# Three feed-forward stages as one pipeline of 16 chunks, fed by a reordered output projection

## The chip, the cores and the metric

The kernel runs on one core of a Trainium2 chip. The metric is the time on the device in microseconds, the median of several runs. PE is TensorE (with PEld, its weight loads), DVE VectorE, ACT ScalarE, POOL GpSimd and SP SyncE, which issues most of the DMAs.

## The reference

A conditioned transformer block over x of 2 x 2048 x 512 in float32, followed by three more blocks. Cut to what matters here:

```python
x1 = x + ctx @ Wo + bo                              # end of the attention, 16 heads of 32
h  = layernorm(x1, eps=1e-5) * g2 + beta2
x2 = x1 + gelu2(h @ W1 + b1) @ W2 + b2              # 512 -> 2048 -> 512, gelu2(x) = x*sigmoid(1.702x)
for b in range(2):                                  # one of 8 experts by batch element, e = index[b]
    y = gelu(x2[b] @ Wi[e] + bi[e]) @ Wo[e] + bo[e] + x2[b]
    x3[b] = layernorm(y, eps=1e-12) * gamma[e] + beta[e]
# then a gate from the mean of x3 over the rows, a low-rank response, an adapter by domain, a layernorm
```

## The kernel before

`program` runs stages one after the other, each in a `Kit` of its own, whose end clears its semaphores and holds all engines at a barrier: `prepare`, `project` (q, k, v), `attend`, `out_proj`, `ffn` three times (tags fa, fb0, fb1), `finish`. Between stages rows go through scratch tensors in DRAM (ctx, x1, x2, x3).

Every float32 product is made of three matmuls of `mm3` (lines 125 to 127): each operand is split in a high part (a copy to fp32r) and a low part (value less high part), and high x high, high x low and low x high are summed in PSUM.

`out_proj` works on 32 tiles of 128 rows, loaded and stored by chunks of 512 rows (1 MB each for ctx, x0 and x1). For tile u ACT widens the inverse softmax sums (line 912), PE turns them into `spread` (890), DVE multiplies them with the context (933, `normalise`), ACT makes the high part (924) and DVE the low part (938), then PE runs 12 matmuls, and DVE adds bo to x0 (953) and the product (961). On DVE the order in iteration u is: normalise(u + 1), low(u), x0 + bo of u, sum of u - 1; on PE: matmuls of u, then transposes of u + 2.

`ffn` works on chunks of 512 rows, 8 in fa (all rows, the first feed-forward) and 4 in each of fb0 and fb1 (one batch element each, with its expert's weights). At its start it loads b1, b2, gain, beta and two chunks of x on SP's queue, then the weights by quarters of 1 MB, w1 and w2 in turn, through two raw buffers (`raw`, which are y and hn or wide); ACT copies each to its high part (1171) and DVE subtracts for the low part (1233). The first quarters come ahead of the first matmul, the others in the first chunk. For a chunk the 16 blocks f of the hidden width run as a pipeline: PE `up` group f (12 matmuls), then `down` group f - 1 (12 matmuls); ACT the activation (1182); DVE the split of the activation (1246 high, 1248 low) in two buffers a. After f = 15 PE turns the next chunk's rows (1133) beside the last two down groups, with ACT's and DVE's high and low parts (1176, 1238). At a chunk's end DVE adds b2 to the PSUM sums (1271) and then x (1274), over all 2048 elements at once, into a buffer y. fa normalises its input first (stats 173, 1212 to 1227), at f = 8 and 9 of the chunk before; fb normalises its output, of chunk n at f = 1 to 3 of chunk n + 1, and POOL multiplies by gain and adds beta (1091, 1095) and adds y to a running sum `wide` (1101), folded at the end into `total` (1104, 1106). During fa POOL runs a Gram-Schmidt loop, four steps per chunk, each with a square root on ACT (1188) and a reciprocal on DVE (1253, 1255).

Loops of more than four chunks are hardware loops of two chunks (`sweep`); all waits are semaphores, and each engine runs its list in order.

Of the kernel before, what the change touches and what calls it, by code (L numbers as in the profile page):

```python
# [21 lines left out]
ALU = mybir.AluOpType  # L22
ACT = mybir.ActivationFunctionType
F32 = mybir.dt.float32
# [510 lines left out]
def attend(nc, d, s, ident, wo, sums, batches, seq, dim, heads):  # L535
# [23 lines left out]
    ctx_v = s["ctx"].rearrange("g p (t m) -> g t p m", m=P)  # L559
# [5 lines left out]
    with Kit(nc) as k:  # L565
# [39 lines left out]
        with nc.Block() as block:  # L605
            @block.sync
            def _(sp):
# [28 lines left out]
                def store_ctx(it):  # L636
                    sp.wait_ge(ctx_ready.sem, ctx_ready.at(it * HG + HG - 1))
                    sp.dma_start(ctx_v[it // NT, it % NT], ctxT[:, it % 2]).then_inc(ctx_out[it % 2].sem, 16)
# [190 lines left out]
def out_proj(nc, d, s, ident, wo, sums, batches, seq, dim, heads):  # L829
# [6 lines left out]
    NCB = seq // CH  # L836
    n_chunks = batches * NCB
    n_tiles = n_chunks * TPC
    DEEP = 4
    ctx_v = s["ctx"].rearrange("(b g) p (n m) -> b n p g m", b=batches, m=CH)  # L840
    x0_v = s["x0"].rearrange("(n t p) c -> n p t c", p=P, t=TPC)
    x1_v = s["x1"].rearrange("(n t p) c -> n p t c", p=P, t=TPC)
    with Kit(nc) as k:
        bo = k.sb("bo", [P, dim])
        inv = k.sb("inv", [P, sums.shape[1]])
        ctx = k.sb("ctx_in", [P, 2, NG, CH])
        x0 = k.sb("x0_in", [P, 2, TPC, dim])
        x1 = k.sb("x1_sb", [P, 2, TPC, dim])
        wide = k.sb("wide_o", [P, 4, KT, P])
        normal = k.sb("normal_o", [P, 2, KT, P])  # L850
        cT = [[k.sb(f"cT{j}{h}", [P, KT, P], F32R) for h in ("hi", "lo")] for j in range(DEEP)]
        inv_v = inv[:].rearrange("p (b g t h) -> p b g t h", b=batches, g=NG, h=HG)
        spread = k.ps("spread_o", [P, 2, KT, P])
        out = k.ps("out_o", [P, 4, dim])
        bo_in = k.sem("bo_in")
        ctx_in, x0_in = [k.count(f"ctx_in{j}", unit=16) for j in range(2)], [k.count(f"x0_in{j}", unit=16) for j in range(2)]
        inv_ready = k.sem("inv_ready")
        wide_ready = k.count("wide_ready")
        spread_done, normal_ready = k.count("spread_done"), k.count("normal_ready")
        hi_ready, lo_ready = k.count("hi_ready_o"), k.count("lo_ready_o")  # L860
        out_done, x1_ready = k.count("out_done"), k.count("x1_ready")
        x1_out = [k.count(f"x1_out{j}", unit=16) for j in range(2)]
        with nc.Block() as block:
            @block.sync
            def _(sp):
                for n in range(n_chunks):
                    if n >= 2:
                        sp.wait_ge(normal_ready.sem, normal_ready.at((n - 1) * TPC - 1))
                    sp.dma_start(ctx[:, n % 2], ctx_v[n // NCB, n % NCB]).then_inc(ctx_in[n % 2].sem, 16)
                    if n == 0:  # L870
                        sp.dma_start(bo[:], d["L0_cond_bo"].partition_broadcast(P)).then_inc(bo_in, 16)
                    if n >= 2:
                        sp.wait_ge(x1_ready.sem, x1_ready.at((n - 1) * TPC - 1))
                    sp.dma_start(x0[:, n % 2], x0_v[n]).then_inc(x0_in[n % 2].sem, 16)
                    if n >= 2:
                        sp.dma_start(x1_v[n - 2], x1[:, n % 2]).then_inc(x1_out[n % 2].sem, 16)
                for n in range(n_chunks - 2, n_chunks):
                    sp.wait_ge(x1_ready.sem, x1_ready.at((n + 1) * TPC - 1))
                    sp.dma_start(x1_v[n], x1[:, n % 2]).then_inc(x1_out[n % 2].sem, 16)
                for j in range(2):  # L880
                    sp.wait_ge(x1_out[j].sem, x1_out[j].at(n_chunks // 2 - 1))

            @block.tensor
            def _(pe):
                def spread_inv(u):
                    pe.wait_ge(wide_ready.sem, wide_ready.at(u))
                    if u >= 2:
# [960 lines left out]
```

## Time and profile before

| | |
|---|---|
| median of 3 runs | 4508.95 us (4500.1 to 4510.39) |
| the profiled execution | 4501.8 us |
| its span, first to last instruction | 4500.3 us |
| PE busy | 4079.4 us, 91% |
| DVE, ACT, POOL busy | 2895.8, 2269.0, 2228.7 us |
| DMA | 896.7 MB, mean 199 GB/s |

The span is some 1.5 us short of the profiled execution's time. Stages follow one another: attention ends at 2537 us, the output projection at 2701, fa at 3491, fb0 at 3896, fb1 at 4315.5, and `finish` takes the rest. A row of the timeline reads: start and length in us, engine, line, operation, output <- inputs, count, and in brackets the idle time of the engine just before and what ended it. Matmuls are pipelined, so that lengths of neighbours overlap; a step's cost is better read from the starts.

### The profile page before, as it was taken

How to read it: one execution, taken by the hardware profiler on the slowest of the kernel's cores; microseconds unless marked ns; L12 is line 12 of the kernel's file. 1: busy time of each engine (PE TensorE's matmuls, PEld its weight loads, DVE VectorE, ACT ScalarE, POOL GpSimd, SP SyncE). 2: the span in 40 equal slices, each digit the busy share in tenths (PEclk: the TensorE clock that was granted, in tenths of full speed). 3: DMA queues.
4: the chain of work that ended last, by engine and by line, in shares of the span. 5: the costliest groups of instructions: out<-in, count | busy, mean ns of one | idle time of the engine just before them, and what ended most of it. 6: DMA issues, size and time to landing. Idle time of an engine off the chain costs nothing. (4 is left out here: it accounts for less than half of the span.)

```text
span 4500.3 us, 90179 instructions
## 1 busy us (share of the span) xinstructions
PE 4079.4 (91%) x35796; PEld 3243.5 (72%) x35860; DVE 2895.8 (64%) x3724; ACT 2269.0 (50%) x3292; POOL 2228.7 (50%) x940
## 2 busy tenths in 40 slices
PE   3996999999999999999999876999999799699967
PEld 2775777777777777777777655877878677577753
DVE  3564788888888888888888655343342344344436
ACT  1111788888888888878888523222222211031113
POOL 0111888988988888898898302222222011102105
PEclk7998999999999999999999997999999899899978
DMA  3878999999999899989988443010000300110031
GB/s 115 299 277 267 347 339 330 335 331 328 347 335 338 310 332 327 348 316 334 342 316 313 165 140 116 19 37 20 19 19 10 110 19 19 54 66 26 22 107 75
DMA packets 314731, 896.74 MB, mean 199 GB/s; under 512 B 40388, under 2 KB 139716, under 8 KB 244868
## 3 DMA queue, kind: packets, MB, share of 16 engines
q1 hardware_dynamic: 300772, 849.95, 53.8%
q0 software_dynamic: 11808, 43.91, 2.7%
q8 instruction: 119, 1.95, 0.2%
q14 instruction: 112, 0.92, 0.1%
q10 hardware_dynamic: 1920, 0.01, 0.0%
HBM read 776.31 MB, written 109.05 MB: 197 GB/s over the span
## 5 line engine op out<-in xcount | busy, mean ns | idle before, releaser
L671 POOL TENSOR_TENSOR scores<-scores,mask 128x2048 f32<-128x2048 f32 x448 | 1827.7, 4120 | 291.3 <-DMA scores<-in_fside_Bx16xSxS 291.2
L772 DVE CUSTOM_DVE_ANT_0 scores<-ps_s,scores 128x2048 f32<-128x2048 f32 x512 | 1173.4, 2292 | 270.4 <-PE ps_s L686 141.9
L696 PE MATMUL ps_t<-ident,scores 128*128 128x128 f32 x8192 | 1119.4, 280 | 1.9 <-DVE probsT L779 1.8
L696 PEld LDWEIGHTS ps_t<-ident,scores 128*128 128x128 f32 x8192 | 886.0, 141 | 242.1 <-DVE probsT L779 128.5
L798 ACT ACTIVATE scores<-scores,neg_top 128x2048 f32<-128x2048 f32 x512 | 1026.5, 2005 | 42.7 <-DVE neg_top L772 33.2
L779 DVE COPY probsT<-ps_t 128x512 f32<-128x512 f32 x1024 | 694.1, 688 | 8.7 <-PE ps_t L696 7.6
L686 PE MATMUL ps_s<-keys,queries 128*128 128x512 f32 x2048 | 650.4, 435 | 45.5 <-DMA keys<-scratch_k 21.7
L805 ACT ACTIVATE probsT<-ps_t 128x512 f32<-128x512 f32 x1024 | 551.5, 589 | 59.0 <-PE ps_t L696 51.2
L730 PE MATMUL ps_pv<-probsT,values 128*32 128x128 f32 x16384 | 557.1, 276 | 0.9 <-DVE probsT L779 0.9
L730 PEld LDWEIGHTS ps_pv<-probsT,values 128*32 128x32 f32 x16384 | 419.4, 109 | 87.4 <-issue 86.6
L686 PEld LDWEIGHTS ps_s<-keys,queries 128*128 128x128 f32 x2048 | 356.9, 192 | 86.4 <-issue 38.1
L1182 ACT ACTIVATE fb_act<-fb_up,fb_b 128x512 f32<-128x512 f32 x128 | 88.3, 690 | 576.9 <-PE fb_up L127 576.9
L1182 ACT ACTIVATE fa_act<-fa_up,fa_b 128x512 f32<-128x512 f32 x128 | 88.3, 690 | 493.5 <-PE fa_up L127 493.3
L813 ACT ACTIVATE ctxT<-ps_pv 32x128 f32<-32x128 f32 x512 | 137.1, 268 | 274.9 <-PE ps_pv L730 270.9
L1091 POOL TENSOR_TENSOR fb_y<-fb_y,fb_gain 128x2048 f32<-128x2048 f32 x6 | 27.6, 4601 | 427.4 <-DVE fb_y L1220 427.4
L125 PE MATMUL fb_up<-fb_xThi,fb_w1hi 128*128 128x512 f32 x512 | 201.0, 393 | 10.0 <-issue 10.0
L125 PE MATMUL fa_up<-fa_xThi,fa_w1hi 128*128 128x512 f32 x512 | 200.5, 392 | 4.9 <-issue 4.9
L126 PE MATMUL fb_up<-fb_xTlo,fb_w1hi 128*128 128x512 f32 x512 | 200.7, 392 | 0.0
L127 PE MATMUL fb_up<-fb_xThi,fb_w1lo 128*128 128x512 f32 x512 | 200.3, 391 | 0.0
L126 PE MATMUL fa_up<-fa_xTlo,fa_w1hi 128*128 128x512 f32 x512 | 200.2, 391 | 0.0
L127 PE MATMUL fa_up<-fa_xThi,fa_w1lo 128*128 128x512 f32 x512 | 200.1, 391 | 0.0
L1246 DVE CAST fb_a1hi<-fb_act 128x512 fp32r<-128x512 f32 x64 | 53.6, 838 | 201.2 <-ACT fb_act L1182 201.2
(360 smaller groups left out, 5689.6 us busy)
## 6 DMA issues: line engine op xcount, KB each, us to landing
scores<-in_fside_Bx16xSxS SPq DMA_DIRECT2D x512, 1024.0 KB, 7.2
mask<-scratch_mask SPq DMA_DIRECT2D x128, 512.0 KB, 8.6
queries<-scratch_q SPq DMA_DIRECT2D x512, 64.0 KB, 3.6
keys<-scratch_k SPq DMA_DIRECT2D x128, 256.0 KB, 7.6
mask_rows<-in_mask_Bx1xSxS_bk POOLq DMA_DIRECT2D x8, 2048.0 KB, 10.7
scratch_mask<-mask_rows POOLq DMA_DIRECT2D x32, 512.0 KB, 5.9
xin<-in_x POOLq DMA_DIRECT2D x8, 1024.0 KB, 13.0
scratch_x<-xm SPq DMA_DIRECT2D x8, 1024.0 KB, 9.5
```

Source lines behind the costliest of these rows:

```text
L125: pe.matmul(out, a[0], b[0], start=start, stop=False)
L126: pe.matmul(out, a[0], b[1], start=False, stop=False)
L127: return pe.matmul(out, a[1], b[0], start=False, stop=stop)
L671: pool.tensor_tensor(scores[:, n % SLOTS], scores[:, n % SLOTS], mask[:, it % 2], ALU.add).then_inc(masked.sem, 1)
L686: last = pe.matmul(ps_s[:, c * MM:(c + 1) * MM], queries[j][:, h, :], keys[gp][h][:, c * MM:(c + 1) * MM], start=True, stop=s != PE_MASKED)
L696: last = pe.transpose(ps_t[:, bank, i * P:(i + 1) * P], scores[:, slot, kt * P:(kt + 1) * P], ident[:])
L730: last = pe.matmul(ps_pv[h * HD:(h + 1) * HD, 0:P], values[:, buf, kt, h * HD:(h + 1) * HD], probsT[:, unit(m, c), i, :], start=(kt == 0), ...
L772: dve.tensor_tensor_reduce(out=part, in0=ps_s[:], in1=part, scale=-1.0, scalar=-LOW, op0=ALU.add, op1=ALU.min, accum_out=neg_top[:, n % HG ...
L779: dve.tensor_copy(probsT[:, unit(n, c)], ps_t[:, bank].rearrange("p (i m) -> p i m", m=P)).then_inc(moved_dve.sem, 1)
L798: act.activation(part, part, ACT.Exp, bias=neg_top[:, n % HG:n % HG + 1], scale=-1.0, accum_out=sums[:, n:n + 1])\
L805: act.activation(probsT[:, unit(n, c)], ps_t[:, c].rearrange("p (i m) -> p i m", m=P), ACT.Copy).then_inc(moved_act.sem, 1)
L1182: act.activation(act_out[:, f % 2], up[:, f % 2], ACT.Gelu_apprx_sigmoid if first else ACT.Gelu, bias=b1[:, f:f + 1]).then_inc(act_ready.s ...
```

## The change

- **Output projection.** It works tile by tile in its loads and stores as well: ctx lies in scratch by tiles of 128 rows, ctx, x0 and x1 move in 256 KB transfers, three tiles ahead. `spread` has four PSUM buffers instead of two, the split context cT two instead of four. DVE's order in iteration u is now normalise(u + 2), low(u + 1), [a weight piece], sum of u; ACT makes the high part of u + 1. POOL adds bo to x0. The sum overwrites x0's buffer.
- **First weights.** Beside it, every fourth tile, SP loads a quarter of W1 or W2 of the first feed-forward (eight of 1 MB, one raw buffer), ACT copies the high part and DVE makes the low part.
- **One feed-forward pipeline.** `ffn` is called once and runs 16 chunks, unrolled: 8 of phase 0 and 4 of each expert. PE's list has no break at a phase. The down group follows its up group by two (LAG 2), with three buffers a. The weights of the next expert replace those in use, quarter by quarter, from f = 4 of the last chunk of a phase to f = 3 of the next: ACT issues the load after activation f, and after f + 1 waits for it and copies the high part; DVE then makes the low part.
- **Sums.** b2 is added to x at f = 13; at the chunk's end four sums of 512 elements, each when its tile's last matmul ends, go into x itself, and there is no y. x of chunk n + 2 is loaded when this buffer has been stored (and, for experts, added to the total).
- **Totals.** POOL adds the four tiles of a chunk to `total` of 512 elements directly.

```diff
@@ out_proj: SP, PE and DVE (ACT: high(u + 1), widen(u + 3), at u % every == 2 the high part of a piece)
+                for u in range(3):
+                    load(u)
+                for u in range(n_tiles):
+                    if u % every == 0:
+                        piece = u // every
+                        if piece >= 1:
+                            sp.wait_ge(w_lo.sem, w_lo.at(piece - 1))
+                        sp.dma_start(raw_pcn, raw_view(piece)).then_inc(raw_in.sem, 16)
+                    if u + 3 < n_tiles:
+                        load(u + 3)
+                    sp.wait_ge(x1_ready.sem, x1_ready.at(u))
+                    sp.dma_start(x1_v[u], x[:, u % ROWS]).then_inc(x1_out[u % ROWS].sem, 16)
...
+                    pool.tensor_tensor(x[:, u % ROWS], x[:, u % ROWS], bo[:], ALU.add).then_inc(biased.sem, 1)
...
-                    if u + 2 < n_tiles:
-                        spread_inv(u + 2)
+                    if u + 3 < n_tiles:
+                        spread_inv(u + 3)
...
+                for u in range(n_tiles):
+                    if u + 2 < n_tiles:
+                        normalise(u + 2)
                     if u + 1 < n_tiles:
-                        normalise(u + 1)
...
+                        low(u + 1)
+                    if u % every == 3:
+                        dve.wait_ge(w_hi.sem, w_hi.at(u // every))
+                        dve.tensor_tensor(part_of(u // every, 1), raw_pcn, part_of(u // every, 0).bitcast(F32), ALU.subtract)\
+                           .then_inc(w_lo.sem, 1)
+                    dve.wait_ge(biased.sem, biased.at(u))
+                    dve.wait_ge(out_done.sem, out_done.at(u))
+                    dve.tensor_tensor(x[:, u % ROWS], out[:, u % OUT, :], x[:, u % ROWS], ALU.add).then_inc(x1_ready.sem, 1)
@@ ffn: weights of the next phase
+                g = (n - (v - 1)) * FT + f
+                for q in range(NQ):
+                    for i in range(2):
+                        if g == 4 * q + 5 + 2 * i:
+                            yield "split", ph, q, i, (ph - 1) * 2 * NQ + 2 * q + i
+                        if g == 4 * q + 4 + 2 * i:
+                            yield "load", ph, q, i, (ph - 1) * 2 * NQ + 2 * q + i
@@ ffn: SP's start
+                e = [None] + [read_index(sp, (experts[b], E)) for b in range(batches)]
...
+                load(0)
+                rows(0)
+                bias_col(0)
+                load(1)
+                bias_row(0)
+                bias_col(1)
@@ ffn: PE
                     for f in range(FT):
...
+                        rise(n, f)
+                        if f >= LAG:
+                            down(n, f - LAG)
+                        if f == FT - 1:
+                            break
+                    for t in range(TPC):
+                        if n + 1 < n_all:
+                            turn(n + 1, t)
                         if t == 1:
                             down(n, FT - 2)
                     down(n, FT - 1)
@@ ffn: ACT, after activation f
+                        for what, to, q, j, piece in pieces(n, f):
+                            if what == "load":
+                                if piece >= 1:
+                                    act.wait_ge(w_lo.sem, w_lo.at(piece - 1))
+                                act.dma_start(hn[:].rearrange("p t c -> p (t c)").rearrange("p (c n) -> p c n", c=KT),
+                                              raw_view(to, q, j, e[to])).then_inc(raw_in.sem, 16)
+                            else:
+                                act.wait_ge(raw_in.sem, raw_in.at(piece))
...
+                act.wait_ge(b1_in, 32)
+                root(0)
@@ ffn: DVE, at f = 13 and at a chunk's end
+                            dve.tensor_tensor(x[:, n % 2], x[:, n % 2], b2[:].unsqueeze(1).broadcast_to([P, TPC, dim]), ALU.add)\
+                               .then_inc(biased.sem, 1)
...
-                    dve.tensor_tensor(y[:], out[:], b2[:].unsqueeze(1).broadcast_to([P, TPC, dim]), ALU.add)\
-                       .then_inc(sums_read.sem, 1)
                     dve.drain()
-                    dve.tensor_tensor(y[:], y[:], x[:, j], ALU.add).then_inc(taken.sem, 1)
...
+                    for t in range(TPC):
+                        dve.wait_ge(tile_done.sem, tile_done.at(n * TPC + t))
+                        dve.tensor_tensor(x[:, n % 2, t, :], out[:, t, :], x[:, n % 2, t, :], ALU.add).then_inc(taken.sem, 1)
```

## Rows read from the trace of the kernel before

**Rows 1.** windows by stage: stretch, length, busy PE PEld DVE ACT POOL, clock, DMA

```profile
2537.00:2701.00 164.00, 113.36 (x512) 87.53 (x512) 85.50 (x129) 37.10 (x65) 0.00 (x0) 0.97 0.44 150
...
2740.00:3491.00 751.00, 719.86 (x3184) 591.41 (x3184) 296.90 (x482) 206.73 (x267) 191.41 (x378) 0.98 0.08 27
...
3524.00:3896.00 372.00, 360.59 (x1584) 296.09 (x1584) 156.61 (x196) 72.03 (x94) 43.40 (x10) 0.99 0.09 32
```

**Rows 2.** timeline of PE in chunk 4 of the first feed-forward stage: start, length

```profile
3109.68 1.03 PE L1133 MATMUL fa_turned<-ident,fa_hn 128*128 128x128 f32 x8
...
3189.35 0.50 PE L125 MATMUL fa_out<-fa_w2hi,fa_a0hi 128*128 128x512 f32 x1 [1.45 <-DVE fa_a0lo L1248]
...
3225.27 0.50 PE L125 MATMUL fa_out<-fa_w2hi,fa_a0hi 128*128 128x512 f32 x1 [1.18 <-DVE fa_a0lo L1248]
...
3281.47 0.50 PE L125 MATMUL fa_out<-fa_w2hi,fa_a0hi 128*128 128x512 f32 x1 [1.46 <-DVE fa_a0lo L1248]
```

**Rows 3.** waits of PE in the feed-forward stages: us in total, times, longest

```profile
PE fb_turned L1133 <- DMA fb_x<-scratch_x: 61.9, 2, 38.2
...
PE fa_out L125 <- DVE fa_a0lo L1248: 30.1, 14, 9.1
...
PE fb_out L125 <- DVE fb_a0lo L1248: 22.2, 12, 3.2
```

**Rows 4.** timeline of two tiles of the output projection

```profile
2641.70 0.50 PE L125 MATMUL out_o<-wo_hi,cT3hi 128*128 128x512 f32 x1 [1.45 <-DVE cT3lo L938]
...
2645.20 0.69 DVE L933 TENSOR_TENSOR normal_o<-spread_o,ctx_in 128x512 f32<-128x512 f32 x1 [2.19 <-PE spread_o L890]
...
2646.55 0.50 PE L125 MATMUL out_o<-wo_hi,cT0hi 128*128 128x512 f32 x1 [1.38 <-DVE cT0lo L938]
```

**Rows 5.** DMA issues: what, queue, count, KB each, median us to landing

```profile
ctx_in<-scratch_ctx SPq DMA_DIRECT2D x8, 1024.0 KB, 5.1
...
scratch_q<-part2hi SPq DMA_DIRECT2D x8, 256.0 KB, 2.5
...
scratch_k<-part1lo SPq DMA_DIRECT2D x8, 256.0 KB, 7.9
```

**Rows 6.** timeline between the output projection and the feed-forward stages

```profile
2701.65 0.37 SPq L879 DMA_DIRECT2D scratch_x<-x_sb  x1
...
2706.95 0.38 SPq L1052 DMA_DIRECT2D fa_b<-in_L_cond_b  x1
...
2718.78 2.47 DVE L173 BATCH_NORM_STATS2 fa_st<-fa_x 128x6 f32<-128x512 f32 x4 [17.16 <-DMA fa_x<-scratch_x]
...
2722.05 1.28 ACT L1166 ACT_TABLE_LOAD   x1 [26.88 <-DVE fa_var L1212]
...
2740.05 0.76 PE L125 MATMUL fa_up<-fa_xThi,fa_w1hi 128*128 128x512 f32 x1 [4.88 <-issue]
```

**Rows 7.** timeline of SP's issues at the start of the second feed-forward stage

```profile
3495.50 0.39 SPq L1070 DMA_DIRECT2D scratch_x<-fa_y  x1
...
3501.84 0.40 SPq L1052 DMA_DIRECT2D fb_b<-in_L_cond_bi  x1
```

**Rows 8.** groups of instructions by line: busy us, mean ns, idle before

```profile
L1171 ACT ACTIVATE fb_w2hi<-fb_wide 128x2048 fp32r<-128x2048 f32 x8 | 15.3, 1911 | 2.0 <-DMA fb_wide<-in_L_cond_Wo 2.0
...
L1233 DVE TENSOR_TENSOR fb_w2lo<-fb_wide,fb_w2hi 128x2048 fp32r<-128x2048 f32 x8 | 18.3, 2291 | 3.1 <-ACT fb_w2hi L1171 3.1
```

**Rows 9.** one tile's instructions: duration ns min, median, max

```profile
L1248 DVE TENSOR_TENSOR fb_a0lo<-fb_act,fb_a0hi x64: 691/693/4917, 3529.9 to 4305.8; 128x512 fp32r<-128x512 f32 x64
```

**Rows 10.** timeline from the last feed-forward matmul to the last stage

```profile
4315.58 2.29 DVE L1271 TENSOR_TENSOR fb_y<-fb_out,fb_b 128x2048 f32<-128x2048 f32 x1 [3.62 <-PE fb_out L127]
...
4320.29 2.47 DVE L173 BATCH_NORM_STATS2 fb_st<-fb_y 128x6 f32<-128x512 f32 x4
...
4330.92 4.49 POOL L1101 TENSOR_TENSOR fb_wide<-fb_wide,fb_y 128x2048 f32<-128x2048 f32 x1 [72.86 <-DVE fb_y L1227]
...
4337.90 1.26 POOL L1106 TENSOR_TENSOR total<-fb_wide 128x512 f32<-128x512 f32 x1
```

More of the change, by code:

```diff
@@ L863, in out_proj @@
+        raw_pcn = raw[:].rearrange("p (c n) -> p c n", c=QF)
         with nc.Block() as block:
@@ L964, in ffn @@
-def ffn(nc, ident, tag, w, index, x_src, x_dst, first, n_chunks, dim, dff, total=None, ortho=None):
+                normalise(1)
+                low(0)
+                for u in range(n_tiles):
+                    if u + 2 < n_tiles:
+                        normalise(u + 2)
+                    if u + 1 < n_tiles:
+                        low(u + 1)
[6 more added lines that the diff above has]
+                    dve.tensor_tensor(x[:, u % ROWS], out[:, u % OUT, :], x[:, u % ROWS], ALU.add).then_inc(x1_ready.sem, 1)
@@ new lines, in ffn @@
+    NCB = seq // CH
+    n_first = batches * NCB
+    n_all = 2 * n_first
+    starts = [0] + [n_first + b * NCB for b in range(batches)]
+    LAG = 2
+    A_BUFS = 3
+    steps = ortho["R"] // n_first
+    spacing = FT // steps
+    E = d["L1_cond_Wi"].shape[0]
+    assert steps * n_first == ortho["R"] and spacing >= 4
+    names = {"w1": ("L0_cond_W1", "L1_cond_Wi"), "w2": ("L0_cond_W2", "L1_cond_Wo"), "b1": ("L0_cond_b1", "L1_cond_bi"),
+             "b2": ("L0_cond_b2", "L1_cond_bo"), "gain": ("L0_cond_g2", "L1_cond_gamma"), "beta": ("L0_cond_beta2", "L1_cond_beta")}
@@ new lines, in rise @@
+                def rise(n, f):
+                    i = n * FT + f
+                    if n in starts[1:] and f % QF == 0:
+                        pe.wait_ge(w_lo.sem, w_lo.at((phase(n) - 1) * 2 * NQ + 2 * (f // QF)))
+                    if i >= 2:
+                        pe.wait_ge(act_ready.sem, act_ready.at(i - 2))
+                    for c in range(KT):
+                        last = mm3(pe, up[:, f % 2, :], (w1[0][:, c, f * P:(f + 1) * P], w1[1][:, c, f * P:(f + 1) * P]),
+                                   (xT[0][:, c, :], xT[1][:, c, :]), c == 0, c == KT - 1)
+                    last.then_inc(up_done.sem, 1)
@@ L1194, in chunk @@
+                    if n + 1 < n_all:
                         turned_hi(n + 1)
-                if first:
-                    root(0)
-                turned_hi(0)
-                for i in range(2):
-                    weights_hi(0, i)
-                sweep(act, n_chunks, chunk, head=2, tail=2)
-                if not first:
-                    root(n_chunks - 1)
+                root(n_all - 1)
             @block.vector
             def _(dve):
-                for c in (lo_ready, split, sums_read, taken) + ((y_ready,) if first else ()):
-                    dve.sem_inc(c.sem, c.head_start)
@@ L1285, in _ @@
-                if not first:
-                    dve.wait_ge(taken.sem, taken.at(n_chunks - 1))
-                    stats(y)
-                    normalise(n_chunks - 1, y, y, whole=True)
+                        if new and f == 6:
+                            dve.wait_ge(x_in[(n + 1) % 2].sem, x_in[(n + 1) % 2].at((n + 1) // 2))
+                            stats(x[:, (n + 1) % 2])
+                            variance(1e-5)
+                        if new and f == 8:
+                            normalise(n + 1, x[:, (n + 1) % 2], hn)
@@ L1780, in program @@
         "v": scratch("v", (rows, dim)),
-        "ctx": scratch("ctx", (batches * (dim // P), P, seq)),
+        "ctx": scratch("ctx", (rows // P, P, dim)),
         "mask": scratch("mask", (batches, seq, seq), BF16),
```

614 lines of the change are left out of this document (307 added, 307 removed).

## The prediction

> **What bounds the kernel now.** The page first: TensorE (PE) is busy 91% of the span, so the first look is at where it is not. The windows by stage [rows 1] show it. The reader is to see three things in them: in the output projection PE works 113 of 164 us, in the three feed-forward stages 720 of 751 and twice 361 of 372, always at a clock of 0.97 to 0.99; between these stages lie stretches in which it does nothing. So inside the feed-forward stages PE is the bound, and time can go only where it waits or where it has been slowed after a wait. The waits of PE [rows 3] say what ended them: the first rows of the two expert stages (61.9 us), and the split of the first activation of a chunk (30.1 and 22.2 us). The attention ahead and the last stage behind are not touched, except that both start from other buffers.
>
> **What PE needs at least.** In a chunk of the first stage two first down matmuls lie 3281.47 - 3189.35 = 92.12 us apart, with two waits of 1.18 and 1.46 us inside [rows 2]. So a chunk without a wait takes **89.48 us**: 32 groups of 12 matmuls (16 up, 16 down) and 16 transposes, of which eight take 1.03 us, 2.06 us in all [rows 2]. A group is then (89.48 - 2.06) / 32 = 2.73 us. The change doesn't alter this work: 16 chunks of it are 1431.7 us.
>
> **The change part by part.**
>
> *Feed-forward, one pipeline.* Now it runs from the first up matmul at 2740.05 [rows 6] to the end of the last down matmul, 4315.45 (0.13 ahead of the sum that it releases [rows 10]): 1575.4 us. What goes: both transitions, with stores, barriers, constants, the first rows (61.9 us of waiting) and the first weights; and the waits at each chunk's start. These come from DVE, which at a chunk's end runs two additions over 2048 elements (2.29 us each [rows 10]) and only then splits the first activation, while PE covers it with two up groups, 5.46 us. Afterwards b2 is added ahead, at f = 13; each of four tiles is summed (0.69 us, as the sum in the projection [rows 4] is of the same 512 elements) as its down matmuls end, the last one some 0.8 us after the last matmul; and PE covers the split with three up groups (LAG 2), 8.2 us. From the end of the first up group, activation 0.95 and split 1.2 us must fit into 5.46: they do, by 3.3 us. What is late next is nothing on PE.
>
> The weights of the experts are the part that could bring a new wait. ScalarE (ACT) issues each quarter's load after activation f, waits for it after f + 1, copies it (1.91 us), and DVE subtracts (2.29 us) [rows 8]. A megabyte lands in 5.1 us [rows 5], a period of f is two groups, 5.46 us; so ACT waits some 0.5 us and the piece is split 0.7 + 0.5 + 1.9 + 2.3 = 5.4 us after activation f + 1 starts. Behind that wait on ACT stand activation f + 2 (not due before 5.46 us) and, at a chunk's end, the copies of the turned rows; behind DVE's stand the split of f + 2 and, in the first of these chunks, the Gram-Schmidt inverse for POOL. PE needs the activation 8.2 us after its up group and the split 13.6 us after it. A piece is due every second f, so 5.4 of 10.9 us are taken. I cost it at **0**, hidden by the two groups of LAG 2; without that cover the 2 us or so by which the row copies move at two chunk ends would show, 4 us. It can't gain: all weight time of before lies in the transitions already counted.
>
> After: 1431.7, less 2.06 (the last chunk turns no next one), plus the slow start (the first matmul took 0.76 us instead of 0.39 [rows 6]; some 3 us until full speed): **1433 us, 142 saved**. Bounds: 1430 (no slow start) and 1431.7 + 16 x 1.3 = 1453, if a wait of the size of the present ones [rows 2] stays in each chunk.
>
> *Output projection.* Tiles start 2646.55 - 2641.70 = 4.85 us apart, of which PE waits 1.38 [rows 4]: normalise, split, then matmuls run in a row, since normalise(u + 1) comes after the transposes behind tile u. The new order is a tile ahead, so a tile costs what PE needs: 2.73 + 4 x 0.13 = 3.25 us. DVE has 3 x 0.69 us per tile plus 2.29 every fourth tile for a weight piece: 2.64 on average; ACT 1.25 + 1.91 / 4. Both stay below 3.25. 32 tiles: 155 before, 104 after.
> New on SP's queue: eight loads of 1 MB, and ctx loads by the tile, only three tiles ahead. ctx(u + 3) is issued after the sum of tile u - 1 and is needed about 1.4 us after the sum of tile u: 4.65 us later. A quiet 256 KB transfer lands in 2.5 us [rows 5]: with 0.9 us of issues ahead, no wait. Every fourth tile it stands behind a megabyte, which lands after 5.1 us [rows 5]: 0.5 + 5.1 + 0.7 = 6.3, a stall of 1.7 us, eight times 14; two more for DVE's long subtraction: **16 us**. The bounds: 0 (if the transfers share the engines so that the small one isn't held), and, if ctx lands in 7.9 us as 256 KB did on a busy queue [rows 5], a tile takes 7.9 + 0.9 - 1.4 = 7.4 us, above the present 4.85. I take 16, since the stage would move about 33 MB in 120 us while 25 MB in 164 us used 0.44 of the DMA engines [rows 1]; for the range I go to 4.85 us a tile, no gain. So 104 + 16 = **120, 35 saved**.
> The other new work there: POOL adds bo, 1.26 us a tile (its last row in [rows 10] is of the same size), off the path by itself. An expert-stage split of 0.69 us took up to 4.92 us [rows 9], beside POOL's additions of 4.5 us [rows 10]: the two engines seem to hold each other up, which is priced in rival 1. The Trainium skill ("SBUF — State Buffer", section "Who interferes with whom") states a rule for this: a DVE instruction with two SBUF inputs and a GpSimd instruction that reads SBUF block each other for the whole instruction. By that rule the change would pay in this stage, since the low split and the weight split are of that kind; the 4.92 us agree with it.
>
> *Between the two.* Now 2740.05 less 2700.9 (end of PE, 0.03 ahead of the last sum): 39.1 us. The last store is 256 KB instead of 1 MB: store and barrier took 5.3 us [rows 6]; with 2.5 us for the transfer, 2.9. Two index reads move ahead of the first load on SP: one costs 6.34 - 5.30 = 1.04 us (the same store and barrier with and without a read [rows 6, 7]). The rows are issued first and land in 5.1 us instead of 11.8 (2706.95 to 2718.78 [rows 6]), and 3.3 us of statistics follow. But ACT first waits for the second phase's bias column, issued behind 2.75 MB: I take 11.5 us after the first load, as the first rows took 11.8 behind 0.8 MB [rows 6]; at the least it is 8.4, when the statistics are ready, and 13 if the last megabyte is waited for as well. From the root to the first up matmul 18.0 us passed, with the last 3.5 of them for the weights, which are now there: 14.5 [rows 6]. Sum: 0.8 + 2.9 + 2.1 + 11.5 + 14.5 = **32, 7 saved** (28 to 36).
>
> *Tail.* The statistics started 4.84 us after the last matmul [rows 10], now 0.9. POOL's total took 4330.92 to 4339.16, 8.24 us; now four additions of 1.26 us and their drains, 5.4. **7 saved.** All other moved DMAs (constants by phase, stores and loads of rows) have half a chunk, 45 us, for 5 us.
>
> **Sum.** 142 + 35 + 7 + 7 = 191 us. Against the profiled execution, 4501.8 us (span 4500.3), that is 4311. It lies 7 us below the median of the runs, 4508.95, and inside their spread of 4500 to 4510; I add half of the 7: **4314**.
>
> **The rivals.**
> 1. *The projection stays a round trip.* POOL's addition holds each low split for up to 1.26 us and each weight split too: 3 x 0.69 + 1.26 + (2.29 + 1.26) / 4 = 4.2 us a tile, 135 us without, 150 with the load stalls: 4330 to 4344. With transfers landing as late as in the projections ahead, 4.85 us and more: 4350. For it: rows 9. Against: POOL works 1.26 of each 3.25 us, not all. Chance 0.27.
> 2. *The waits at chunk starts stay* (the change doesn't do what it says): 16 chunks at 1.3 to 3.2 us [rows 2, 3], 21 to 51 us: 4335 to 4365. Against it the 3.3 us of room worked out above. Chance 0.08.
> 3. *Slower than before: ACT's queue.* If a weight load lands late, activations stand behind it. From issue the second-next activation has 10.9 - 0.75 - 1.91 = 8.2 us and PE another 7.2, so it decides from 15.4 us a megabyte; to eat 191 us, 16 pieces must each land after 27 us. The same transfers land in 5.1 [rows 5] in a stage that uses 0.08 of the DMA engines [rows 1]. Time 4520. Chance 0.02.
> 4. *Better:* no load stalls in the projection: 4298. Chance 0.1.
>
> **How the numbers follow.** The forecast, 4305 to 4325, has 0.53. The range reaches down to 4294 (rival 4 with the lower bounds of the transition) and up to 4350 (most of rival 1, part of rival 2), leaving out 0.1 to 0.15. A difference of 0.3% is about what a measurement of this kernel can tell from no change. All but rival 3 lie more than 3% below 4509: faster 0.97, same 0.01, slower 0.02.
>
> **What would show it.** A chunk's period of 89.5 us throughout, without a row of PE waiting for an a-split or for rows from scratch; one stretch of PE from the first up matmul to the last of about 1433 us; projection tiles near 3.25 us with a longer one each fourth, waiting for the ctx load; no PE wait on the pieces of w1 and w2. Wrong would be: tiles that wait for the low split beside POOL's addition (rival 1), a wait of PE after each chunk (rival 2), or ACT idle for raw weights over 10 us (rival 3).

## The result and the profile after

The changed kernel takes **4368.0 us** (median of 4 runs, 4367.02 to 4372.89) beside 4509.06 us for the kernel before in the same comparison. The ratio is 0.9693, with a 95% interval of 0.9677 to 0.971: faster by 3.1%, 141 us, where 195 were forecast. 4368 lies above the range of 4294 to 4350. The four stretches of the sum, from the traces:

| stretch | before | forecast | after |
|---|---|---|---|
| tiles of the output projection | 153.4 | 120 | 143.8 |
| its end to the first up matmul | 39.1 | 32 | 33.9 |
| first up to end of the last down matmul | 1575.4 | 1433 | 1461.4 |
| from there to the first matmul of `finish` | 25.2 | 18.4 | 18.2 |

For the projection of before the prediction had 155, 32 times one pitch of 4.85 us. The four are 54 us over their forecast, as much as the total is over its own (4368 for 4314). 28 of them lie in the feed-forward, 24 in the projection, 2 between the two.

Windows by stage of the kernel after (stretch, length, busy PE PEld DVE ACT POOL, clock, DMA share, GB/s), to be read beside [rows 1]:

```profile
2547.66:2691.48 143.82, 116.81 (x500) 92.04 (x500) 91.34 (x100) 48.47 (x68) 46.23 (x31) 0.91 0.64 220
2604.60:2608.40 3.80, 0.05 (x1) 0.00 (x0) 1.30 (x3) 0.57 (x2) 0.68 (x1) 1.00 1.04 381
2608.45:2612.10 3.65, 3.65 (x9) 2.86 (x10) 2.88 (x3) 2.33 (x3) 2.36 (x2) 0.56 0.65 213
2612.20:2616.00 3.80, 3.80 (x20) 3.11 (x19) 2.74 (x4) 1.15 (x2) 1.29 (x1) 0.99 0.38 121
2725.39:4186.80 1461.41, 1461.41 (x6384) 1180.74 (x6384) 625.03 (x941) 368.45 (x473) 298.60 (x419) 1.00 0.10 34
```

The last row is the surprise. In the feed-forward PE is busy in every one of 1461.41 us, at full clock, and it still takes 28 us longer than the sum made from the kernel before. There is no wait left to look for. The waits of PE in the feed-forward confirm it ([rows 3] had 61.9, 30.1 and 22.2 us); both rows are at its very start:

```profile
PE up L125 <- DVE pair_lo L1302: 1.4, 1, 1.4
PE turned_ffn L1179 <- DVE pair_lo L1302: 0.6, 1, 0.6
```

So the matmuls themselves must be longer. Groups by line (busy us, mean ns) of the kernel before, in fa:

```profile
L126 PE MATMUL fa_up<-fa_xTlo,fa_w1hi 128*128 128x512 f32 x512 | 200.2, 391 | 0.0
...
L126 PE MATMUL fa_out<-fa_w2lo,fa_a1hi 128*128 128x512 f32 x256 | 99.6, 389 | 0.0
```

and the same groups of the kernel after:

```profile
L126 PE MATMUL up<-pair_lo,w_hi 128*128 128x512 f32 x1024 | 407.2, 398 | 0.0
...
L126 PE MATMUL out_ffn<-w_lo,a1hi 128*128 128x512 f32 x340 | 134.7, 396 | 0.0
```

Same shape, same operation, same clock, and 7 ns more. 16 chunks have 6144 such matmuls.

In the projection PE does wait, for low splits. Its waits (total, times, longest):

```profile
PE out_o L125 <- DVE cT0lo L978: 24.9, 8, 4.4
PE out_o L125 <- DVE cT1lo L978: 3.0, 5, 0.9
```

Of the first eight, one (0.95 us) lies ahead of the first tile; the other seven, 1.46 to 4.4 us, each follow a weight piece. One of the seven, in the timeline of DVE, SP, ACT and PE:

```profile
2596.82 2.28 DVE L992 TENSOR_TENSOR w_lo<-raw_o,w_hi 128x2048 fp32r<-128x2048 f32 x1
2599.02 0.68 DVE L996 TENSOR_TENSOR x_o<-out_o,x_o 128x512 f32<-128x512 f32 x1
...
2600.99 0.68 DVE L996 TENSOR_TENSOR x_o<-out_o,x_o 128x512 f32<-128x512 f32 x1
2607.10 0.69 DVE L974 TENSOR_TENSOR normal_o<-spread_o,ctx_in 128x512 f32<-128x512 f32 x1 [5.43 <-DMA ctx_in<-scratch_ctx]
2607.71 0.68 DVE L978 TENSOR_TENSOR cT0lo<-normal_o,cT0hi 128x512 fp32r<-128x512 f32 x1
...
2600.09 0.43 SPq L900 DMA_DIRECT2D raw_o<-in_L_cond_W  x1
2600.56 0.58 SPq L886 DMA_DIRECT2D ctx_in<-scratch_ctx  x1
...
2600.51 0.63 ACT L951 ACTIVATE cT0hi<-normal_o 128x512 fp32r<-128x512 f32 x1 [2.38 <-DVE normal_o L974]
...
2608.45 0.50 PE L125 MATMUL out_o<-pair_hi,cT0hi 128*128 128x512 f32 x1 [3.80 <-DVE cT0lo L978]
```

A split of a weight piece (2.28 us) holds back the sum of a tile to 2599.02. SP issues the next piece and the next context only when that sum is done (2600.09 and 2600.56), while DVE catches up and ends the next sum at 2601.67. DVE can use the context 6.54 us after its issue; it stands idle for 5.43 us, PE for 3.80. The late context is that of tile 15, and PE waits for tile 14: the high part of tile 14 was done at 2601.14 and DVE free at 2601.67, so its low split could have run then, but on DVE's list low(u + 1) stands behind normalise(u + 2), and so behind the context of the next tile. Behind the wait PE's granted clock is 0.56 for 3.65 us (near the lower level of 1.2 GHz), then 0.99 (2.4 GHz): in the windows above, nine matmuls in 3.65 us and then twenty instructions in 3.80. The trace has 52 of 384 matmuls of this stage over 0.55 us long, and their starts lie 0.43 instead of 0.23 us apart, which is another 10 us; they stand at the stage's start and behind the six waits of 3.3 to 4.4 us.

The rows that answer to [rows 6] and [rows 10]:

```profile
2696.75 0.38 SPq L1106 DMA_DIRECT2D x_ffn<-scratch_x  x1
...
2712.28 0.20 ACT L1231 ACTIVATE sd_ffn<-var_ffn 128x4 f32<-128x4 f32 x1 [5.16 <-DMA b<-in_L_cond_bi]
...
2725.39 0.79 PE L125 MATMUL up<-pair_hi,w_hi 128*128 128x512 f32 x1 [1.41 <-DVE pair_lo L1302]
...
4205.03 1.22 PE L1637 MATMUL ps_f<-ones_f,total 128*128 128x1 f32 x5 [18.22 <-DVE ones_f L1794]
```

### The profile page after: what moved, and what is told of

Same layout as the page of the kernel before. It is cut to its first block and busy times, and to the rows that moved or that the text cites. A ratio compares the mean times of both kernels' runs of the same rounds, so it can differ in the third digit from the quotient of the medians.

```text
span 4366.6 us, 90061 instructions
## 1 busy us (share of the span) xinstructions
PE 4098.0 (94%) x35860; PEld 3240.5 (74%) x35860; DVE 2886.7 (66%) x3738; ACT 2287.8 (52%) x3306; POOL 2287.6 (52%) x990
## 5 line engine op out<-in xcount | busy, mean ns | idle before, releaser
L772 DVE CUSTOM_DVE_ANT_0 scores<-ps_s,scores 128x2048 f32<-128x2048 f32 x512 | 1173.4, 2292 | 272.2 <-PE ps_s L686 142.6
L1250 ACT ACTIVATE act_out<-up,b 128x512 f32<-128x512 f32 x256 | 176.2, 688 | 988.8 <-PE up L127 988.6
L686 PEld LDWEIGHTS ps_s<-keys,queries 128*128 128x128 f32 x2048 | 357.2, 192 | 88.9 <-issue 39.3
L125 PE MATMUL up<-pair_hi,w_hi 128*128 128x512 f32 x1024 | 405.9, 396 | 1.4 <-DVE pair_lo L1302 1.4
L126 PE MATMUL up<-pair_lo,w_hi 128*128 128x512 f32 x1024 | 407.2, 398 | 0.0
L127 PE MATMUL up<-pair_hi,w_lo 128*128 128x512 f32 x1024 | 403.9, 394 | 0.0
L1150 POOL TENSOR_TENSOR x_ffn<-x_ffn,gain 128x2048 f32<-128x2048 f32 x7 | 32.3, 4615 | 574.6 <-issue 385.6
L125 PEld LDWEIGHTS up<-pair_hi,w_hi 128*128 128x128 f32 x1024 | 193.6, 189 | 49.5 <-DVE pair_lo L1302 1.8
L127 PEld LDWEIGHTS up<-pair_hi,w_lo 128*128 128x128 f32 x1024 | 192.7, 188 | 46.7
L126 PEld LDWEIGHTS up<-pair_lo,w_hi 128*128 128x128 f32 x1024 | 192.5, 188 | 44.6
L1332 DVE CAST a2hi<-act_out 128x512 fp32r<-128x512 f32 x85 | 50.4, 593 | 242.1 <-ACT act_out L1250 242.1
L1332 DVE CAST a0hi<-act_out 128x512 fp32r<-128x512 f32 x86 | 46.4, 539 | 245.2 <-ACT act_out L1250 245.2
```

The lines of the kernel that those rows point to most:

```text
L125: pe.matmul(out, a[0], b[0], start=start, stop=False)
L126: pe.matmul(out, a[0], b[1], start=False, stop=False)
L127: return pe.matmul(out, a[1], b[0], start=False, stop=stop)
L686: last = pe.matmul(ps_s[:, c * MM:(c + 1) * MM], queries[j][:, h, :], keys[gp][h][:, c * MM:(c + 1) * MM], start=True, stop=s != PE_MASKED)
L772: dve.tensor_tensor_reduce(out=part, in0=ps_s[:], in1=part, scale=-1.0, scalar=-LOW, op0=ALU.add, op1=ALU.min, accum_out=neg_top[:, n % HG ...
L1250: act.activation(act_out[:, f % 2], up[:, f % 2], ACT.Gelu_apprx_sigmoid if ph == 0 else ACT.Gelu, bias=b1[:, ph % 2, f:f + 1]).then_inc(a ...
```

## The experiments

e1 and e12 were timed four times, the other runs once, and stretches come from one profiled execution each. The projection differs by 1.3 us between two kernels that share its code (143.8 in the changed kernel, 145.1 in e9), so less than that is no finding.

**The pace of the matmuls (e1, e2, e3, e5, e14, e6).** Theory: what changed is where the operands lie in SBUF. The places are read from the built programs, since the trace doesn't show them; all are given as the rest of the address after division by 1024 bytes, for the start of a buffer (the slices that matmuls read begin multiples of 512 bytes behind it). Before, the turned rows xT and the activation buffers a began at 0. After, the turned rows (`pair`) begin at 672 and the buffers a at 64, because what is allocated ahead of them differs. The weights are at 768 in both. Rival: the long run without a break, or the new order of up and down groups. Unused pads of so many 4-byte elements move the places and change no instruction. (pad_2 also moves the small Gram-Schmidt buffers behind a; the expert chunks don't use these, and in e3 they take 90.43 us each like those of phase 0.)

```diff
+        k.sb("pad_0", [P, 88])
         pair = [k.sb(f"pair_{h}", [P, KT, CH], F32R) for h in ("hi", "lo")]
+        k.sb("pad_1", [P, 168])
...
+        k.sb("pad_2", [P, 240])
         a = [[k.sb(f"a{j}{h}", [P, CH], F32R) for h in ("hi", "lo")] for j in range(A_BUFS)]
```

This is e1; e2 has pad_0 and pad_1 alone, e3 pad_2 alone; e5 has 120, 136 and 48, e14 has 152, 104 and 16.

> Two unused tensors around the pair and one ahead of the a-buffers move both to SBUF addresses that are multiples of 1024 bytes, where the kernel before had them; in the changed kernel they lie 672 and 64 bytes past such a multiple. All else keeps its address modulo 1024. Theory (the place of the operands sets the pace of the fp32r matmuls): the pitch in the feed-forward falls from 233 to 227.5 ns and the stage from 1461 to about 1433 us, the kernel from 4368 to about 4339. Rival (the pace comes from the long unrolled stream, or the three a-buffers): the stage stays at 1461 and the kernel within 5 us of 4368.

> Only the pair (the turned rows, moving operand of the up matmuls, and Wo in the projection) is moved to a multiple of 1024 bytes. If each operand's place counts by itself, the up matmuls fall to the pitch of before (389 ns long) and the down ones stay at 394 to 398: the stage at about 1447 us, half the gain. If one misplaced operand anywhere slows all, or the rival holds, 1461.

> Only the a-buffers (stationary operand of the down matmuls) are moved to a multiple of 1024 bytes. By the theory the down matmuls fall to 389 ns and the up ones stay at 394 to 398: 1447 us. If only the moving operand's place counts, nothing changes: 1461.

> Pads put the turned rows (pair) at 128 and the three activation buffers at 256 from a multiple of 1024 bytes; before had both at 0, the changed kernel has them at 672 and 64. If what slows a matmul is an address that isn't a multiple of 128 bytes, both kinds are fast: 389 to 393 ns, feed-forward from the first up to the end of the last down 1423 us as in e1, total about 4332. If only a multiple of 1024 is fast: 395 to 398 ns, 1461 us and 4368. If 256 is wanted, up matmuls stay at 396 to 398 and down matmuls fall to 390 to 393: 1447 us, 4359.

> Turned rows at 256 and activation buffers at 128 from a multiple of 1024 bytes (e5 had 128 and 256). If a multiple of 256 is what both kinds need, up matmuls take 389 to 393 ns and down matmuls 395 to 398, feed-forward 1443 to 1448 us, total 4350 to 4360. If the stationary operand (the activations) is content with 128, both are fast: 1423 us. If the moving one (the turned rows) needs more than 256, up stays at 395 to 398; with slow down matmuls as well 1461 us.

| run | pair at | a at | up, ns | down, ns | feed-forward | total |
|---|---|---|---|---|---|---|
| after | 672 | 64 | 394 to 398 | 395 to 397 | 1461.4 | 4368.0 |
| e1 | 0 | 0 | 390 | 389 to 392 | 1423.0 | 4331.93 |
| e2 | 0 | 64 | 391 to 392 | 395 to 398 | 1447.2 | 4359.15 |
| e3 | 672 | 0 | 396 to 398 | 390 to 393 | 1447.1 | 4359.0 |
| e5 | 128 | 256 | 395 to 396 | 390 to 393 | 1444.8 | 4358.75 |
| e14 | 256 | 128 | 389 to 394 | 394 to 398 | 1448.8 | 4358.73 |

The ratio of e1 to the kernel before is 0.9617 (0.96 to 0.9633). The same two groups in e1:

```profile
L126 PE MATMUL up<-pair_lo,w_hi 128*128 128x512 f32 x1024 | 399.1, 390 | 0.0
...
L126 PE MATMUL out_ffn<-w_lo,a1hi 128*128 128x512 f32 x340 | 132.4, 389 | 0.0
```

and in e5, where only the down matmuls, whose stationary operand is a, are fast:

```profile
L126 PE MATMUL up<-pair_lo,w_hi 128*128 128x512 f32 x1024 | 404.3, 395 | 0.0
...
L126 PE MATMUL out_ffn<-w_lo,a1hi 128*128 128x512 f32 x340 | 132.8, 391 | 0.0
```

Each kind of matmul follows the place of its own operand: 0 and 256 are fast, 64, 128 and 672 slow. For the moving operand at 256 the picture is mixed, in e14:

```profile
L125 PE MATMUL up<-pair_hi,w_hi 128*128 128x512 f32 x1024 | 403.7, 394 | 1.4 <-DVE pair_lo L1303 1.4
L127 PE MATMUL up<-pair_hi,w_lo 128*128 128x512 f32 x1024 | 402.8, 393 | 0.0
L126 PE MATMUL up<-pair_lo,w_hi 128*128 128x512 f32 x1024 | 398.6, 389 | 0.0
```

Also, moving both gains 38.4 us, while moving one gains 14.2 and 14.3. The fast kind takes 391 to 392 ns while the other is slow and some 1.5 ns less when both are fast, so a matmul's length isn't only a matter of its own operand; why isn't settled. The reverse test puts the places into the kernel before, in each of its feed-forward stages (xT at 32, a at 64; what is allocated behind them moves along):

```diff
+        k.sb(f"{tag}_pad_0", [P, 8])
         xT = [k.sb(f"{tag}_xT{h}", [P, KT, CH], F32R) for h in ("hi", "lo")]
...
+        k.sb(f"{tag}_pad_1", [P, 8])
         a = [[k.sb(f"{tag}_a{j}{h}", [P, CH], F32R) for h in ("hi", "lo")] for j in range(2)]
```

> The kernel before, its turned rows moved by 32 bytes and its activation buffers by 64 bytes in each feed-forward stage, nothing else. Theory (the place of the operands sets the pace of the matmuls): up and down matmuls rise from 389 to 393 to 395 to 398 ns, a chunk gets 1.5 to 2.4 us longer, 16 chunks 25 to 38 us: total 4531 to 4545 beside 4506 to 4509. Rival (the long unbroken run of PE, or the new order, slows the matmuls): nothing changes, 389 to 393 ns and 4500 to 4512.

Measured: 4544.79 us beside 4508.35, slower by 36.4. Its groups:

```profile
L126 PE MATMUL fa_up<-fa_xTlo,fa_w1hi 128*128 128x512 f32 x512 | 202.6, 396 | 0.0
...
L126 PE MATMUL fa_out<-fa_w2lo,fa_a1hi 128*128 128x512 f32 x256 | 101.2, 395 | 0.0
```

The old order with moved operands is as slow per matmul as the new one, so the rival is out.

**The late context (e4, e7, e11, e10).** Theories: the context stands behind a megabyte in SP's queue; or the megabyte takes the shared DMA engines; or the load is simply issued too late. e4 issues the context ahead of the piece:

```diff
+                    if u + 3 < n_tiles:
+                        load(u + 3)
                     if u % every == 0:
...
-                    if u + 3 < n_tiles:
-                        load(u + 3)
```

> Output projection only: on SP's queue the loads of tile u + 3 are issued ahead of the weight piece of 1 MB instead of behind it. Theory (every fourth tile waits 3.3 to 4.4 us because its ctx stands behind the piece in the queue): the ctx of u + 3 lands some 4 us after its issue, the next one stands behind only what is left of the piece, and the eight waits fall to under 1.5 us each; the stage from 143.8 to about 115 to 125 us, the kernel to about 4345. Rival (the waits come from DVE's long weight split and from POOL's additions, or transfers share the engines whatever the order): the waits stay and the stage changes by under 5 us.

Measured: 4365.57 us, tiles 136.7. PE's waits fell from 27.9 to 20.1 us only, and moved to the following tile, whose context now stands behind the piece. e7 takes the pieces out of SP's queue; ACT issues them on its own:

```diff
+                    if u % every == 0:
+                        piece = u // every
+                        if piece >= 1:
+                            act.wait_ge(w_lo.sem, w_lo.at(piece - 1))
+                        act.dma_start(raw_pcn, raw_view(piece)).then_inc(raw_in.sem, 16)
```

> The 1 MB weight pieces of the projection are issued by ScalarE on its own DMA queue; SP's queue holds only the context and row loads and the stores. If the context load is late because it stands behind the megabyte in SP's queue, the waits of PE in the projection (27.9 us, eight of 3 to 4.4) fall below 6 us and the tiles take 115 to 122 us instead of 143.8; total 4340 to 4348. If the megabyte holds it by the shared DMA engines, the waits stay at 15 to 28 us, tiles 133 to 144, total 4357 to 4368.

Measured: 4363.87 us, tiles 139.9, waits 28.2 us. DMA issues of e7 (count, KB, median us to landing):

```profile
raw_o<-in_L_cond_W ACTq DMA_DIRECT2D x8, 1024.0 KB, 6.1
...
ctx_in<-scratch_ctx SPq DMA_DIRECT2D x28, 256.0 KB, 4.3
```

The median of 4.3 us (4.5 in the kernel after) mixes loads with and without a piece beside them. The load of tile 15, first of the kernel after, then of e7:

```profile
ctx_in<-scratch_ctx SPq DMA_DIRECT2D x1, 256.0 KB, 6.4
```

```profile
ctx_in<-scratch_ctx SPq DMA_DIRECT2D x1, 256.0 KB, 6.6
```

The seven loads that are issued just behind a piece and are late landed after 5.7 to 6.5 us behind it in SP's queue, and after 5.9 to 6.6 us with the piece in another. The queue isn't the cause. e11 loads each piece as four of 256 KB, one per tile, into two buffers (`quarter(m)` waits for the low part of the piece before the last one):

```diff
+                    sp.dma_start(raw_pcn(piece)[:, c], raw_view(piece)[:, c]).then_inc(raw_in[piece % 2].sem, 16)
...
+                    quarter(u + 2)
```

> Each weight piece of 1 MB comes as four loads of 256 KB, one per tile, into two buffers; loads stay three tiles ahead. If the burst of a megabyte ahead of one tile's context is what makes it late, an even stream of 1 MB per tile takes the waits away (below 6 us instead of 27.9) and the tiles take 108 to 120 us; total 4332 to 4345. If it is the stage's whole traffic (33 MB in 120 us would be 275 GB/s), every tile waits a little instead of each fourth one: tiles 130 to 144, total 4355 to 4368.

Measured: 4358.47 us, tiles 124.7, between the two expectations: the long waits are gone, seventeen short ones remain (14.2 us in all, the longest 1.8). e10 gives the loads one more tile of lead:

```diff
-    CTX, ROWS, SPREAD, OUT = 4, 6, 4, 4
+    CTX, ROWS, SPREAD, OUT = 5, 7, 4, 4
...
-                    if u + 3 < n_tiles:
-                        load(u + 3)
+                    if u + 4 < n_tiles:
+                        load(u + 4)
```

> Context and rows are loaded four tiles ahead instead of three, with one more buffer each; the megabyte pieces stay in SP's queue. If the late context load only lacks lead (it lands some 7 us after its issue, and one more tile is 3.3 to 4.2 us), the 27.9 us of PE waits fall below 6, the clock stays up and the tiles take 110 to 120 us; total 4335 to 4345. If the DMA engines are the bound in this stage (0.63 of the time busy at 219 GB/s, but in bursts), the waits fall by less than half: tiles 132 to 144, total 4356 to 4368.

Measured: 4346.11 us, tiles 114.1, waits:

```profile
PE out_o L125 <- DVE cT1lo L978: 6.9, 9, 1.6
PE out_o L125 <- DVE cT0lo L978: 0.7, 1, 0.7
```

The stage moved 31.7 MB in 114 us, 278 GB/s, so the DMA engines were not its bound at 220. One more tile of lead takes away 29.7 of the 39.8 us above the bare 104. Just behind a piece a context still lands after 5.8 to 6.7 us; it is only needed later.

**GpSimd beside VectorE (e8, e13).** Both add bo to 8 of 512 columns only; e13 has e10's lead as well.

```diff
-                    pool.tensor_tensor(x[:, u % ROWS], x[:, u % ROWS], bo[:], ALU.add).then_inc(biased.sem, 1)
+                    pool.tensor_tensor(x[:, u % ROWS, :8], x[:, u % ROWS, :8], bo[:, :8], ALU.add).then_inc(biased.sem, 1)
```

> GpSimd adds bo to 8 of 512 columns of each row only, so the bias is left out of the other 504; its addition falls from 1.28 us to about 0.2. If GpSimd's addition holds VectorE's low splits, those fall from 1000 to 1226 ns to 0.7 us, 32 of them 13 us less VectorE time, and part of it shows on PE: tiles 128 to 138 us instead of 143.8. If the context load alone sets the waits, the tiles stay at 140 to 144 us though the splits get shorter.

> Loads four tiles ahead, and GpSimd adds bo to 8 of 512 columns only (the other 504 lack the bias). If what is left of PE's waits in the projection (7.6 us in e10, all for a low split) comes from splits beside GpSimd's addition, they fall below 2 us, the splits take 0.7 us, and the tiles 106 to 111 us instead of 114.1. If it comes from context loads that are still late (6.7 us of VectorE's idle time in e10), waits stay at 4 to 8 us and the tiles at 112 to 115.

The low splits of the kernel after and then of e8 (busy us, mean ns):

```profile
L978 DVE TENSOR_TENSOR cT1lo<-normal_o,cT1hi 128x512 fp32r<-128x512 f32 x16 | 19.6, 1226 | 0.0
```

```profile
L978 DVE TENSOR_TENSOR cT1lo<-normal_o,cT1hi 128x512 fp32r<-128x512 f32 x16 | 11.0, 686 | 0.0
```

In e8 the splits are 14 us shorter in sum, and the tiles take 142.6 us instead of 143.8 (total 4370.8): no gain clear of the spread, since the context is late anyway. In e13, with the context in time, the same edit takes the tiles from 114.1 to 105.9 us (total 4336.82):

```profile
2554.07:2659.94 105.87, 105.00 (x500) 84.77 (x500) 77.27 (x100) 48.60 (x68) 14.74 (x30) 0.99 0.84 298
```

**The second group of cover (e9).** The down group of f follows the up group of f + 1 again:

```diff
-    LAG = 2
+    LAG = 1
...
-                        if f >= LAG:
+                        if f >= LAG and f - LAG < FT - 2:
```

> The changed kernel with LAG 1: the down matmuls of f follow the up matmuls of f + 1, as in before, with everything else of the new order kept. If the second group of cover is what took the waits at the chunks' starts away, they come back at the size of before, 1.3 to 3.2 us in 16 chunks, and some at the weight pieces: 21 to 55 us, the feed-forward 1482 to 1516 us, total 4389 to 4423. If the earlier sums of y are what took them away, PE has no wait beyond the 4 us at two weight exchanges: 1461 to 1466 us, total 4368 to 4373.

Measured: 4413.99 us, feed-forward 1499.4. The size is as the first theory had it, the pattern isn't. Windows of phase 0, and behind one wait in the expert chunks:

```profile
2733.28:3463.00 729.72, 728.21 (x3180) 588.76 (x3180) 294.54 (x503) 223.20 (x282) 191.89 (x379) 1.00 0.08 29
...
3590.96:3596.60 5.64, 5.64 (x13) 4.45 (x14) 2.97 (x2) 0.00 (x0) 3.90 (x3) 0.50 0.53 196
```

In phase 0 PE doesn't wait even with one group of cover, so there LAG 2 isn't what took the waits away. The early sums are the likely reason; no run puts the old sums back. In the expert chunks, POOL multiplies the chunk before by gain and adds beta, 2048 elements each, and DVE's splits beside them are held (timeline of e9):

```profile
3583.27 2.66 DVE L1332 CAST a1hi<-act_out 128x512 fp32r<-128x512 f32 x1 [2.31 <-ACT act_out L1250]
3586.00 4.90 DVE L1334 TENSOR_TENSOR a1lo<-act_out,a1hi 128x512 fp32r<-128x512 f32 x1
...
3581.04 4.61 POOL L1150 TENSOR_TENSOR x_ffn<-x_ffn,gain 128x2048 f32<-128x2048 f32 x1 [123.16 <-DVE x_ffn L1290]
...
3590.96 0.79 PE L125 MATMUL out_ffn<-w_hi,a1hi 128*128 128x512 f32 x1 [2.85 <-DVE a1lo L1334]
```

Undisturbed, the two splits take 0.43 and 0.69 us. A wait of 2.85 us follows, and then 13 matmuls in 5.64 us at a granted clock of 0.50, where they take 3.0 at full clock: this wait costs nearly twice its length. Six such waits and two shorter ones, beside seven multiplications by POOL, make 19.0 us; the two weight exchanges add 1.85 us each, and the other 15 of the 38 us are slow matmuls (13 to 19 in the 5.6 us behind each of the six, where 24 fit). The same splits in the changed kernel are as long (2.65 and 4.95 us), and PE doesn't notice them under two groups.

**Both repairs (e12).** The pads of e1 and the lead of e10:

> The pads of e1 and the loads four tiles ahead of e10 together. If the two causes are separate, their gains add: feed-forward 1423 us as in e1 instead of 1461, projection tiles 112 to 114 us (114.1 in e10, some 1.5 less with matmuls of 391 instead of 396 ns), total 4306 to 4312. If they share a cause (the clock, say), the total stays above 4318.

Measured: **4300.36 us** (4296.15 to 4302.81), ratio to the kernel before 0.9542 (0.9526 to 0.9558), and 67.6 us faster than the change as it was made:

```profile
2553.62:2667.36 113.74, 105.76 (x500) 84.97 (x500) 88.45 (x100) 48.70 (x68) 54.87 (x31) 0.98 0.79 279
2700.36:4123.10 1422.74, 1422.20 (x6384) 1179.39 (x6384) 630.58 (x941) 368.41 (x473) 293.96 (x419) 1.00 0.10 35
```

The two gains add: 38.7 and 30.1 us in their stretches. 4368.0 less both is 4299.2, 1.2 us from the measured total; the expectation, 4306 to 4312, lay above this sum of the two gains.

## Why the prediction was right and wrong

**Wrong: "The change doesn't alter this work: 16 chunks of it are 1431.7 us."** It alters where the operands lie. With them at 672 and 64 a chunk takes 1461.4 / 16 = 91.3 us, with both at 0 it takes 88.9 (e1, e12), a little less than the 89.48 that was read, since that chunk held slow matmuls behind its waits (0.4 us of it can be seen in the starts). The step that failed is the claim that equal instructions cost equal time; the bounds of this term, 1430 to 1453, came from waits alone, so that 1461 lay outside.

**Wrong: the stalls of the projection, 16 us.** Bare tiles were right: 3.23 to 3.24 us between tile starts with no wait, where 3.25 was forecast, some 104 us for 32. But 40 us lie on top: 27 of waits inside the stage, some 10 of slow matmuls, and 3 that stay open. 24 of the waits are the seven places behind pieces, 3.4 us each on average, where the sum had eight stalls of 1.7, 14 us. Both sides of that stall failed: that it "is needed about 1.4 us after the sum of tile u: 4.65 us later", and the 6.3 us until the context is there. Counted from the end of a tile's sum, as the prediction counts, the place shown has (2599.70 to 2607.10) 7.4 us instead of 6.3: the piece took 5.97 us to land instead of 5.1, and the context came 0.95 behind it instead of 0.7. And the context was needed after 3.6 us instead of 4.65 (PE was free at 2604.65, and 1.35 us pass from normalise to the matmul), because two edits meet: the weight split, priced by itself at 2 us in all, delays the sum that lets SP issue the context, and the piece follows in the same place, so that the next sum ends 2.0 us after this one and not 3.25. On average of the seven it is 7.1 and 3.7 us. The slow matmuls behind the waits, some 10 us with the stage's start, have no term in the sum of this stage.

**Right: no wait in the feed-forward, the weight exchange at 0.** PE waited for no piece. ACT waited for five of the 16, 15.2 us in all and once 7.7 (a megabyte that it could use only 9.3 us after the issue), where some 0.5 us for each was forecast. Read as a sum, the sign set for rival 3, ACT idle for raw weights over 10 us, was met and cost PE nothing, so it was a poor sign. LAG 2 covers more than was said of it: without it the row copies were to cost 4 us, and e9 has 1.85 us at each of the two exchanges, but e9 is 38 us longer. The forecast looked at the weight pieces and row copies only, and missed POOL's two operations per expert chunk, though [rows 9] had the 4.92 us that they cost.

**Right within 2 us: the transition, partly by luck, and the tail.** 33.9 and 18.2 us for 32 and 18.4. In the tail the parts are right too (POOL's total took 5.5 us, 5.4 forecast). Inside the transition errors met: store, barrier and reads took 5.3 us (5.8 forecast), the root came 15.5 us after the first load instead of 11.5, held by the bias column as forecast but later than the 13 given as the most, and the rest took 13.1 instead of 14.5.

**The rivals.** Rival 1 had the tiles at 135 to 150 us and a total of up to 4350. The tiles came out there, but not for its reason: between pieces they take 3.24 us, not 4.2, and in e8 the stage is only 1.2 us shorter without most of POOL's addition as long as the loads are late. It is 8.2 us once they aren't (e13). The Trainium skill ("SBUF — State Buffer", section "Who interferes with whom") has this lock for VectorE instructions with two SBUF inputs, and says that a cast can meet it as well, under conditions; the splits of 1226 and 686 ns and the cast of 2.66 us agree. Rival 2, waits at chunk starts, didn't come; without LAG 2 there are waits in the expert chunks, beside POOL's operations (e9). Rival 3 didn't come. Rival 4, no load stalls, is what no run of the whole kernel shows: with more lead the tiles take 114.1 us (e10), and 105.9 only when most of POOL's addition is left out too (e13). That the queue made no difference in e7 agrees with the Trainium skill ("DMA: Bandwidth & Descriptors", section "Issuing engines are not separate DMA queues"), by which transfers of all issuing engines share the same DMA engines; the forecast, which held the small load behind the large one in SP's queue, came within about 1 us of the landing by a reason that e7 doesn't bear out.

**Left open.** Why the place of an operand sets the pace, and why the two places together give more than their sum; the weights' own place was never moved. Whether low(u + 1) ahead of normalise(u + 2) on DVE's list would do without more lead wasn't tried: by the rows above tile 14 would not wait, and tile 15 some 1.3 us, an estimate (its context at 2607.10, high and low part and the start of the matmul by 2609.2, PE free at 2607.9). Whether the constants' order could shorten the transition wasn't tried either.

## What to carry to other kernels

When PE is busy without a gap and still too slow, compare the mean length of the same matmul in both kernels, and then the addresses of its operands: any edit of the allocation can move them, and three pads of under 1 KB each gave back 38 us here. Count the lead of a load from its issue in the delayed case, when the engine that releases the issue has just done its longest piece of work, not from the average, and look for what else stands behind it on the waiting engine's list. A cause can be hidden by another one (taking POOL's addition away gained nothing clear of the spread, then 8.2 us), so try repairs together before one is called worthless.

## What the runs showed of the hardware

- An fp32r matmul of 128x128 by 512 took 389 to 393 ns in the trace with its activations or turned rows at 0 or, for the activations, at 256 of 1024 bytes, and 394 to 398 at 32, 64, 128 and 672 (groups without waits); with the turned rows at 256 it was 389, 393 and 394. Over 6144 matmuls that is 38 us.
- A wait of PE of 2.85 us cost another 2.6 us behind it, at a granted clock of 0.50 (the most of six such waits; the least had 19 matmuls instead of 24 in the 5.6 us behind it).
- A megabyte issued about 1 us or less ahead held a 256 KB load as much from another queue (5.9 to 6.6 us to landing) as from its own (5.7 to 6.5; seven loads each); without one beside it such a load landed after some 2.7 to 2.9 us.
- A cast of 128x512 took 2.66 us instead of 0.43 beside POOL's multiplication, a subtraction 4.90 instead of 0.69.
